# K held in SBUF and W1 streamed from HBM, in a fused attention and FFN kernel on eight cores

## The chip, the cores and the metric

The kernel runs on all 8 cores of one Trainium2 chip. Every core runs the same program on its own share of the batch, and no core waits for another. The metric is the device time of the slowest core, in microseconds.

## What is computed

One layer over x of shape 16 x 4096 x 1024 (f32). `SEQ` is 4096, D is 1024 and FF is 4096.

```python
xn = _layernorm(x)                                  # over the last axis
Q = xn @ Wq + bq;  K = xn @ Wk + bk;  V = xn @ Wv + bv
S_ = jnp.tril(Q @ K^T) / 32                         # zeros, not -inf, above the diagonal
A = softmax(S_);  attn = einsum('bqk,bql->bql', A, V)   # row sum of A, times V
t(W) = clip(round(W / max(mean|W|, 1e-8)), -1, 1)       # ternary weights
ffn = gelu(xn @ t(W1).T + b1) @ t(W2).T + b2
out = x + attn + ffn
```

The attention output is V times the row sum of A, so K is needed only for the scores of Q against all earlier keys, and no K or V of another row enters the output itself.

## The kernel before

A core has two sequences of 4096 rows. It works on super-tiles of 256 rows: `NST` = 16 a sequence, `NSUP` = 32 in all; g is the index of a super-tile in its sequence. Everything is written in program order through an `Emitter`, which keeps for every named buffer the semaphore value of its last write and of its reads since, and puts the waits that follow in front of each operation. Each engine's queue is in that order. All instructions are recorded from one helper (L676; DMA issues of SP wait at L673), so the rows are read by the names of the tiles.

**Order.** Layer norm and attention of super-tiles 0 and 1; `emit_prep`; then for each super-tile `emit_ln_finish(sup)`, `emit_ffn(sup - 1)`, `emit_attn(sup)`.

**`emit_prep`** reads W1 and W2 (f32, 1 MB tiles, SP queue) twice: once for the mean of their absolute values (ScalarE), once to make ternary bf16 tiles (VectorE: two compares into `t1v` and `t2v`, a subtraction), which TensorE transposes and VectorE copies from PSUM. The transposed W1 stays in SBUF, in `w1t_sb` (64 KB a partition). The transposed W2 goes to HBM (`w2t`), in 16 writes that GpSimd's queue issues.

**`emit_attn`** transposes the normalized rows into `xnt`, makes Q (`qt`) and K (`ktcur`, this super-tile's only): 64 matmuls of 256 columns each. GpSimd's queue writes `ktcur` to HBM (`kthbm`). For the scores, SP's queue brings all earlier K back in chunks of 512 keys (`load_ktchunk`, two DMAs of 512 KB in rows of 512 B for a chunk) into a double buffer `ktbuf`. A chunk takes 2 x 8 matmuls of 512 columns into `ps_s`, and ScalarE takes the exponentials and their sum (`term`). There are (g + 1) // 2 chunks; the first two loads are issued ahead of the loop, the load of chunk c + 2 after the matmuls of chunk c. Both DMAs of a chunk write the key `ktbuf:{cb}`, so the second is issued when the first has landed. Then come three groups of 128 keys from `ktcur`.

**`emit_ffn`** makes V (`emit_v`, twice 2 x 8 matmuls of 512 columns), and then runs over 32 slices f of FF: `emit_h(f)` is 8 matmuls of 256 columns with `w1t_sb` as weights and a gelu into `hT`, `emit_o2(f)` is 4 matmuls of 512 columns with `w2buf`. W2 comes in 16 chunks of two slices (512 KB each, rows of 2 KB), in a double buffer. The order on TensorE is v(0) h(0) h(1) v(1), then o2(f-2) h(f) for f = 2..31, and o2(30) o2(31). The load of chunk m + 2 is written after o2(2m + 1):

```python
for f in range(2, NFT):
    emit_o2(f - 2)
    if (f - 2) % 2 == 1 and (f - 2) // 2 + 2 < 16:
        load_w2chunk((f - 2) // 2 + 2)
    emit_h(f)
```

The functions that the change touches, and what calls them:

Of the kernel before, what the change touches and what calls it, by code (L numbers as in the profile page):

```python
# [101 lines left out]
def build_program(nc, B, SEQ):  # L102
# [18 lines left out]
    out_h = nc.dram_tensor("out", [ROWS, D], F32, kind="ExternalOutput")  # L121
    kthbm = nc.dram_tensor("kthbm", [B * NST * 8 * 128, 256], BF16, kind="Internal")
    w1tern_h = nc.dram_tensor("w1tern", [FF, D], BF16, kind="Internal")
    w2tern_h = nc.dram_tensor("w2tern", [D, FF], BF16, kind="Internal")
    w2t_h = nc.dram_tensor("w2t", [FF, D], BF16, kind="Internal")
# [54 lines left out]
    s_x = [em.sem("s_x0"), em.sem("s_x1")]  # L180
    s_kt = [em.sem(f"s_kt{i}") for i in range(4)]
# [3 lines left out]
    s_ktw = em.sem("s_ktw")  # L185
    s_ow = [em.sem("s_ow0"), em.sem("s_ow1")]
# [41 lines left out]
    def emit_prep():  # L228
# [60 lines left out]
        for tt in range(16):  # L289
            buf, bkey = pB(tt % 2), pkeys[tt % 2][0:2]  # L290
            DMA("sync", s_pl[tt % 4],
                buf.rearrange("p (two c) -> p two c", two=2),
                w1_h.ap()[tt * 256:(tt + 1) * 256, :].rearrange("(two p) c -> p two c", p=128),
                writes=bkey)
            wtv, wtk = tern_tile(buf, bkey[0], 0, 1, tt % 2)
            grp = []
            for u in range(2):
                for j in range(NJ):
                    k = u * NJ + j
                    grp.append(("transpose",  # L300
                                (psqk_bf[:, k * 128:(k + 1) * 128],
                                 wtv[:, u * 1024 + j * 128:u * 1024 + (j + 1) * 128],
                                 ident[:]), {}))
            E("tensor", None, None, group=grp, reads=wtk + ["ident"],
              writes=["psqk:0", "psqk:1"])
            for u in range(2):
                E("vector", "tensor_copy",
                  (w1t_sb[:].rearrange("p (j f) -> p j f", j=NJ)[:, :, (tt * 2 + u) * 128:(tt * 2 + u + 1) * 128],
                   psqk_bf[:, u * 1024:(u + 1) * 1024].rearrange("p (j c) -> p j c", j=NJ)),
                  reads=["psqk:0", "psqk:1"], writes=["w1t"])  # L310

        for qq2 in range(2):
            for j in range(NJ):
# [7 lines left out]
                for fs in range(16):  # L321
# [102 lines left out]
    def emit_attn(sup):  # L424
# [5 lines left out]
        for i in range(2):  # L430
            grp = []
            for j in range(NJ):
# [9 lines left out]
              reads=[f"psqk:{i}"], writes=[xntk])  # L442
        for wsb, wkey, bias_sb, bias_key, dest, destkey in (
                (wq_sb, "wq", bql, "bql", qt, "qt"),
                (wk_sb, "wk", bkl, "bkl", ktcur, "ktcur")):
            for mj in range(NJ):
                bank = mj % 2
                ps = ps_qk[:, bank * 512:bank * 512 + 256]
                grp = []
                for ki in range(NJ):  # L450
                    grp.append(("matmul",
                                (ps, wsb[:, ki * D + mj * 128:ki * D + (mj + 1) * 128],
                                 xntv[:, ki * 256:(ki + 1) * 256]),
                                {"start": ki == 0, "stop": ki == NJ - 1}))
                E("tensor", None, None, group=grp,
                  reads=[wkey, xntk], writes=[f"psqk:{bank}"])
                E("scalar", "activation",
                  (dest[:, mj * 256:(mj + 1) * 256], ps, AF.Identity),
                  {"bias": bias_sb[:, mj:mj + 1]},
                  reads=[f"psqk:{bank}", bias_key], writes=[destkey])  # L460
        base = (b * NST + g) * 8 * 128
        DMA("gpsimd", s_ktw,
            kthbm.ap()[base:base + 1024, :].rearrange("(j p) c -> p j c", p=128),
            ktcur[:].rearrange("p (j c) -> p j c", j=NJ),
            reads=["ktcur"], writes=[f"kthbm:{b}:{g}"])
        nch = (g + 1) // 2
        def load_ktchunk(c):
            cb = c % 2
            nsup_in = 2 if 2 * c + 1 < g else 1
            for gg in range(nsup_in):  # L470
                cbase = (b * NST + 2 * c + gg) * 8 * 128
                DMA("sync", s_kt[cb * 2 + gg],
                    ktbuf[:, cb * 4096:(cb + 1) * 4096].rearrange(
                        "p (j gg c) -> p gg j c", j=NJ, gg=2)[:, gg],
                    kthbm.ap()[cbase:cbase + 1024, :].rearrange(
                        "(j p) c -> p j c", p=128),
                    reads=[f"kthbm:{b}:{2 * c + gg}"],
                    writes=[f"ktbuf:{cb}"])

        for c in range(min(nch, 2)):  # L480
            load_ktchunk(c)

# [14 lines left out]
        for c in range(nch):  # L497
            cb = c % 2
# [12 lines left out]
            if c + 2 < nch:  # L511
                load_ktchunk(c + 2)
        ps = ps_qk[:, 512:512 + 128]
        grp = []
        for j in range(NJ):
            grp.append(("matmul",
                        (ps, qt[:, j * 256 + 128:j * 256 + 256],
                         ktcur[:, j * 256:j * 256 + 128]),
                        {"start": j == 0, "stop": j == NJ - 1}))
        E("tensor", None, None, group=grp, reads=["qt", "ktcur"], writes=["psqk:1"])  # L520
        term(1, ps, ["psqk:1"], 128)
        for qs in range(2):
            ps = ps_qk[:, qs * 512:qs * 512 + 128]
            grp = []
            for j in range(NJ):
                grp.append(("matmul",
                            (ps, qt[:, j * 256 + qs * 128:j * 256 + (qs + 1) * 128],
                             ktcur[:, j * 256 + qs * 128:j * 256 + (qs + 1) * 128]),
                            {"start": j == 0, "stop": j == NJ - 1}))
            E("tensor", None, None, group=grp, reads=["qt", "ktcur"], writes=[f"psqk:{qs}"])  # L530
            mv = msk[:, 0:128]
# [5 lines left out]
    def emit_ffn(sup):  # L537
# [6 lines left out]
        def load_w2chunk(k):  # L544
# [4 lines left out]
                reads=[f"w2t:{k // 8}:{j}" for j in range(NJ)], writes=[f"w2buf:{wb}"])  # L549

        load_w2chunk(0)
        load_w2chunk(1)
        def emit_h(f):
            bank = f % 2
            ps = ps_qk[:, bank * 512:bank * 512 + 256]
            grp = []
            for ki in range(NJ):
                grp.append(("matmul",
                            (ps, w1t_sb[:, ki * FF + f * 128:ki * FF + (f + 1) * 128],
                             xntv[:, ki * 256:(ki + 1) * 256]),  # L560
                            {"start": ki == 0, "stop": ki == NJ - 1}))
            E("tensor", None, None, group=grp, reads=["w1t", xntk], writes=[f"psqk:{bank}"])
            E("scalar", "activation",
# [90 lines left out]
    for sup in range(2, NSUP):  # L654
        if sup + 1 < NSUP:
# [70 lines left out]
```

How the kernel before makes its waits and increments, by code:

```python
        def go(eng):  # L670
            for waits, group, (s, amt) in lst:
                for ws, wv in waits:
                    eng.wait_ge(ws.h, wv)
                last = None
                for method, args, kwargs in group:
                    last = getattr(eng, method)(*args, **kwargs)
                if last is not None and s is not None:
                    last.then_inc(s.h, amt)
```

## Time and profile before

| | us |
|---|---|
| the two runs | 4176.68 and 4558.82, median 4367.75 |
| profiled execution, device time | 4176.49 |
| its span, on the slowest core (5) | 4175.0 |
| spans of the 8 cores | 4145.3 to 4175.0 |
| TensorE matmuls busy in the span | 3278.8 (79%) |
| DMA, mean busy share of 16 engines | about 44% |

The profile page shows for each engine how long it was busy and what it waited for, in forty slices of the span, and the chain of work that ended last. "PE" is TensorE's matmuls, "PEld" its weight loads, "DVE" VectorE, "ACT" ScalarE, "POOL" GpSimd, "SP" SyncE, which only issues DMAs here. Matmuls are pipelined: a 512-column matmul is shown with 379 ns, while the next one starts about 215 ns after it. So starts are compared, not durations. `w2buf<-w2t` reads "into w2buf, from w2t".

### The profile page before, as it was taken

The page shows a single profiled execution, that of the slowest core. Times are in us where ns is not written, and L with a number is a line of the kernel's source. Part 1 is how long each engine was busy: PE and PEld are TensorE (multiplying, and loading weights), DVE is VectorE, ACT ScalarE, POOL GpSimd, SP SyncE. Part 2 cuts the span into 40 slices and gives each one's busy share as a digit, 9 for nine tenths or more (in the row PEclk, how much of TensorE's full clock was granted, in tenths as well). Part 3 has the DMA queues.
Part 4 walks back from the last instruction along what each step waited for, and adds up shares of the span by engine and source line. Part 5 has one row for each costly group of instructions (what it writes and reads, how often), then busy time and mean ns, then how long its engine had stood idle before and what let it go on. Part 6 is the DMA issues. An engine that isn't in the chain of part 4 may idle for free.

```text
span 4175.0 us, 58968 instructions; the slowest of 8 cores (4145.3 to 4175.0 us)
## 1 busy us (share of the span) xinstructions
PE 3278.8 (79%) x21510; PEld 2049.4 (49%) x21510; DVE 610.4 (15%) x1115; ACT 1159.3 (28%) x2622; POOL 122.5 (3%) x183
## 2 busy tenths in 40 slices
PE   2112399989888888887887989998888878888788
PEld 2012256555555545544454656655555544554454
DVE  1036511111011101101010111111110110110000
ACT  1420023333232222222222333333222222322222
POOL 0000100000000000000000000000000000000000
PEclk9555599999999999999999999999999989998899
DMA  5655544444344444434534344444443434343443
GB/s 112 212 196 161 167 147 133 135 138 123 122 129 127 130 143 131 132 122 126 150 118 127 126 134 135 127 127 126 131 140 123 127 121 147 122 140 118 126 132 121
DMA packets 431642, 563.88 MB, mean 135 GB/s; under 512 B 16644, under 2 KB 262404, under 8 KB 427270
## 3 DMA queue, kind: packets, MB, share of 16 engines
q1 hardware_dynamic: 402902, 461.52, 35.4%
q0 software_dynamic: 28464, 98.58, 8.3%
q8 instruction: 185, 3.03, 0.3%
q14 instruction: 91, 0.75, 0.1%
HBM read 507.61 MB, written 58.72 MB: 136 GB/s over the span
## 4 chain that ended last, share of the span: by engine, by line
PE 63%; DMA 20%; DVE 9%; issue 4%; ACT 3%; DVEq 0%; SPq 0%; ACTq 0%; POOL 0%; POOLq 0%
PE ps_qk L676 31%; PE ps_s L676 12%; DMA ktbuf<-kthbm 10%; PE ps_o2a L676 10%; PE ps_o2b L676 9%; DMA w2buf<-w2t 6%; ACT dump L676 2%; DMA xld<-w 2%; DVE w2buf L676 2%; DVE xnbf L676 1%; DVE xnt L676 1%; DVE outst L676 1%; DVE dump L676 1%; DVE tmpst L676 1%; DVE sts L676 1%
## 5 line engine op out<-in xcount | busy, mean ns | idle before, releaser
L676 PE MATMUL ps_qk<-xnt,w1t_sb 128*128 128x256 bf16 x8192 | 1056.4, 273 | 0.0
L676 PEld LDWEIGHTS ps_qk<-xnt,w1t_sb 128*128 128x128 bf16 x8192 | 801.6, 98 | 304.3
L676 ACT ACTIVATE hT<-ps_qk,b1l 128x256 bf16<-128x256 f32 x1024 | 482.3, 474 | 1432.1 <-PE ps_qk L676 1431.7
L676 PE MATMUL ps_s<-ktbuf,qt 128*128 128x512 bf16 (+1 forms) x2048 | 509.5, 412 | 284.1 <-DMA ktbuf<-kthbm 281.2
L676 PE MATMUL ps_o2a<-w2buf,hT 128*128 128x512 bf16 x2048 | 609.1, 379 | 42.9 <-DMA w2buf<-w2t 41.3
L676 PE MATMUL ps_o2b<-w2buf,hT 128*128 128x512 bf16 x2048 | 608.9, 379 | 0.0
L676 PEld LDWEIGHTS ps_s<-ktbuf,qt 128*128 128x128 bf16 x2048 | 215.9, 108 | 569.4 <-issue 413.6
L676 PE MATMUL ps_qk<-xnt,wq_sb 128*128 128x256 bf16 x2048 | 294.1, 314 | 134.4 <-DVE xnt L676 134.2
L676 PEld LDWEIGHTS ps_qk<-xnt,wq_sb 128*128 128x128 bf16 x2048 | 218.4, 112 | 206.7 <-issue 139.7
L676 PEld LDWEIGHTS ps_o2b<-w2buf,hT 128*128 128x128 bf16 x2048 | 199.9, 98 | 242.0
L676 ACT ACTIVATE dump<-ps_s 128x512 bf16<-128x512 f32 (+1 forms) x256 | 146.0, 570 | 619.7 <-PE ps_s L676 619.7
L676 DVE TENSOR_SCALAR sts<-sts 128x1 f32<-128x1 f32 x192 | 29.0, 152 | 1549.8 <-ACT dump L676 1541.2
L676 PE MATMUL ps_s<-wv_sb,xnt 128*128 128x512 bf16 x1024 | 246.3, 384 | 0.0
L676 PEld LDWEIGHTS ps_o2a<-w2buf,hT 128*128 128x128 bf16 x2048 | 188.6, 98 | 110.9 <-issue 86.5
L676 PE MATMUL ps_qk<-xnt,wk_sb 128*128 128x256 bf16 x2048 | 236.0, 272 | 1.1 <-ACT ktcur L676 0.5
L676 DVE TENSOR_TENSOR msk<-ps_qk,trilm_sb 128x128 f32<-128x128 f32 x64 | 18.7, 292 | 1385.9 <-PE ps_qk L676 1353.0
L676 PEld LDWEIGHTS ps_qk<-xnt,wk_sb 128*128 128x128 bf16 x2048 | 182.6, 97 | 50.3 <-issue 2.6
L676 ACT ACT_TABLE_LOAD x62 | 79.5, 1283 | 458.4 <-PE ps_qk L676 377.5
L676 PE MATMUL ps_qk<-ident_sb,dump 128*128 128x128 bf16 x512 | 59.7, 309 | 183.7 <-DVE dump L676 183.7
L676 ACT ACTIVATE qt<-ps_qk,bql 128x256 bf16<-128x256 f32 x256 | 121.4, 474 | 270.9 <-PE ps_qk L676 270.7
L676 ACT ACTIVATE ktcur<-ps_qk,bkl 128x256 bf16<-128x256 f32 x256 | 121.4, 474 | 110.9 <-PE ps_qk L676 110.3
L676 PEld LDWEIGHTS ps_s<-wv_sb,xnt 128*128 128x128 bf16 x1024 | 90.2, 98 | 122.3 <-issue 32.9
(59 smaller groups left out, 1307.2 us busy)
## 6 DMA issues: line engine op xcount, KB each, us to landing
w2buf<-w2t SPq DMA_DIRECT2D x512, 512.0 KB, 3.7
ktbuf<-kthbm SPq DMA_DIRECT2D x240, 512.0 KB, 5.1
xld<-x POOLq DMA_DIRECT2D x64, 512.0 KB, 6.4
outst<-w SPq DMA_DIRECT2D x32, 1024.0 KB, 5.9
xld<-w SPq DMA_DIRECT2D x32, 1024.0 KB, 6.1
out<-outst POOLq DMA_DIRECT2D x64, 512.0 KB, 4.3
kthbm<-ktcur POOLq DMA_DIRECT2D x32, 512.0 KB, 4.5
w2t<-ktbuf POOLq DMA_DIRECT2D x16, 512.0 KB, 5.4
```

Of the source, the lines that this page charges most:

```text
L676: last = getattr(eng, method)(*args, **kwargs)
```

## The change

K of a whole sequence is kept in SBUF in `kbuf` (64 KB a partition), where ScalarE writes it directly. The HBM copy of K, its write and its reloads are gone. The SBUF space comes from `w1t_sb`: the transposed W1 now goes to HBM in `emit_prep` (16 writes of 512 KB from GpSimd's queue), and every super-tile's FFN reads it back in 16 chunks of two slices (512 KB in rows of 512 B) through a double buffer `w1buf`, on SP's queue beside the W2 chunks. In `emit_prep` the scratch buffers of the compares and the stage of W2 are other tiles, and the copy of a W1 tile out of PSUM is one of 2048 columns where there were two of 1024.

```diff
-    w1t_sb = sb("w1t_sb", [128, NJ * FF], BF16)
+    kbuf = sb("kbuf", [128, NJ * 4096], BF16)
+    w1buf = sb("w1buf", [128, 2 * 2048], BF16)
     w2buf = sb("w2buf", [128, 2 * 2048], BF16)
-    ktbuf = sb("ktbuf", [128, 2 * 4096], BF16)
-    ktcur = sb("ktcur", [128, 2048], BF16)
...
-        t1v, t1k = w2buf[:, 0:2048], ["w2buf:0"]
-        t2v, t2k = w2buf[:, 2048:4096], ["w2buf:1"]
+        t1v, t1k = qt[:], ["qt"]
+        t2v, t2k = tmpst[:], ["tmpst:0", "tmpst:1"]
...
-            for u in range(2):
-                E("vector", "tensor_copy",
-                  (w1t_sb[:].rearrange(...)[:, :, (tt * 2 + u) * 128:(tt * 2 + u + 1) * 128], ...
+            stage = w1buf[:, (tt % 2) * 2048:(tt % 2 + 1) * 2048]
+            skey = f"w1buf:{tt % 2}"
+            E("vector", "tensor_copy", (stage, psqk_bf[:, 0:2048]), ...
+            DMA("gpsimd", s_gp[tt % 4],
+                w1t_h.ap()[tt * 1024:(tt + 1) * 1024, :].rearrange("(j p) c -> p j c", p=128),
+                stage.rearrange("p (j c) -> p j c", j=NJ),
+                reads=[skey], writes=[f"w1t:{tt}"])
...
-                (wk_sb, "wk", bkl, "bkl", ktcur, "ktcur")):
+                (wk_sb, "wk", bkl, "bkl",
+                 lambda mj: kbuf[:, mj * SEQ + g * 256:mj * SEQ + (g + 1) * 256], "kbuf")):
...
-        DMA("gpsimd", s_ktw, kthbm..., ktcur..., reads=["ktcur"], writes=[f"kthbm:{b}:{g}"])
-        def load_ktchunk(c): ...
-        for c in range(min(nch, 2)):
-            load_ktchunk(c)
...
-                                 ktbuf[:, cb * 4096 + j * 512:cb * 4096 + j * 512 + w]),
+                                 kbuf[:, j * SEQ + c * 512:j * SEQ + c * 512 + w]),
...
-                  reads=["qt", f"ktbuf:{cb}"], writes=[f"pss:{qs}"])
+                  reads=["qt", "kbuf"], writes=[f"pss:{qs}"])
...
+        def load_w1chunk(k):
+            wb = k % 2
+            DMA("sync", s_w1[wb],
+                w1buf[:, wb * 2048:(wb + 1) * 2048].rearrange("p (j c) -> p j c", j=NJ),
+                w1t_h.ap()[k * 1024:(k + 1) * 1024, :].rearrange("(j p) c -> p j c", p=128),
+                reads=[f"w1t:{k}"], writes=[f"w1buf:{wb}"])
+
+        load_w1chunk(0)
+        load_w1chunk(1)
         load_w2chunk(0)
         load_w2chunk(1)
...
-                            (ps, w1t_sb[:, ki * FF + f * 128:ki * FF + (f + 1) * 128],
+                            (ps, w1buf[:, base:base + 128],
...
             if (f - 2) % 2 == 1 and (f - 2) // 2 + 2 < 16:
+                load_w1chunk((f - 2) // 2 + 2)
                 load_w2chunk((f - 2) // 2 + 2)
```

## Rows read from the trace of the kernel before

**Rows 1.** The page's chain of work that ended last, by share of the span

```profile
PE ps_qk L676 31%; PE ps_s L676 12%; DMA ktbuf<-kthbm 10%; PE ps_o2a L676 10%; PE ps_o2b L676 9%; DMA w2buf<-w2t 6%; ACT dump L676 2%; DMA xld<-w 2%; DVE w2buf L676 2%; DVE xnbf L676 1%; DVE xnt L676 1%; DVE outst L676 1%; DVE dump L676 1%; DVE tmpst L676 1%; DVE sts L676 1%
```

**Rows 2.** The waits, whole span, core 5: engine, line, waited for, us, times, longest

```profile
PE ps_s L676 <- DMA ktbuf<-kthbm: 281.2, 54, 10.5
PE ps_o2a L676 <- DMA w2buf<-w2t: 41.3, 58, 2.1
```

**Rows 3.** Timeline, TensorE, attention with g = 8: start us, us, group

```profile
3029.79 7.07 PE L676 MATMUL ps_s<-ktbuf,qt 128*128 128x512 bf16 x32
3045.68 5.89 PE L676 MATMUL ps_s<-ktbuf,qt 128*128 128x512 bf16 x24 [8.82 <-DMA ktbuf<-kthbm]
```

**Rows 4.** Stretches on core 5, columns in the first line

```profile
core 5: us, PE busy (x) PEld busy (x) DVE busy (x) ACT busy (x) POOL busy (x), PEclk, DMA share, GB/s
110.00:250.00 140.00, 5.63 (x62) 4.63 (x59) 4.10 (x13) 66.43 (x83) 2.00 (x3) 0.54 0.67 231
262.00:378.00 116.00, 29.84 (x256) 26.03 (x256) 76.89 (x79) 0.00 (x0) 0.00 (x0) 0.50 0.43 145
3070.00:3110.00 40.00, 39.92 (x276) 26.66 (x275) 0.00 (x0) 10.91 (x23) 0.00 (x0) 1.00 0.45 152
3110.00:3120.00 10.00, 9.13 (x63) 5.87 (x62) 0.00 (x0) 2.37 (x5) 0.00 (x0) 1.00 0.60 180
```

**Rows 5.** Groups by form: shape, count, busy us, mean ns, idle before

```profile
L676 PE MATMUL ps_s<-ktbuf,qt 128*128 128x512 bf16 x1792 | 474.2, 429 | 268.1 <-DMA ktbuf<-kthbm 267.1 <-ACT dump L676 0.7 <-PE ps_s L676 0.2
```

**Rows 6.** Tile ktbuf, its matmuls: duration ns min/median/max, first and last start

```profile
L676 PE MATMUL ps_s<-ktbuf,qt x2048: 269/379/634, 112.0 to 4096.8; 128*128 128x512 bf16 x158, 128*128 128x256 bf16 x29
```

**Rows 7.** Timeline, ScalarE, last copy of K

```profile
3030.10 0.47 ACT L676 ACTIVATE ktcur<-ps_qk,bkl 128x256 bf16<-128x256 f32 x1 [0.40 <-PE ps_qk L676]
```

**Rows 8.** Timeline, TensorE, FFN: an undisturbed stretch, and a late load

```profile
3078.73 0.59 PE L676 MATMUL ps_o2a<-w2buf,hT 128*128 128x512 bf16 x2
...
3079.60 1.04 PE L676 MATMUL ps_qk<-xnt,w1t_sb 128*128 128x256 bf16 x8
...
3082.21 0.59 PE L676 MATMUL ps_o2a<-w2buf,hT 128*128 128x512 bf16 x2
...
3114.39 1.04 PE L676 MATMUL ps_qk<-xnt,w1t_sb 128*128 128x256 bf16 x8
3116.30 0.59 PE L676 MATMUL ps_o2a<-w2buf,hT 128*128 128x512 bf16 x2 [0.87 <-DMA w2buf<-w2t]
```

**Rows 9.** Timeline, SP's queue: issue of that late load

```profile
3111.16 0.36 SPq L676 DMA_DIRECT2D w2buf<-w2t  x1
```

**Rows 10.** DMA issues, that load: count, KB, us to landing

```profile
w2buf<-w2t SPq DMA_DIRECT2D x1, 512.0 KB, 5.0
```

**Rows 11.** The page's DMA issues: count, KB each, median us to landing

```profile
w2buf<-w2t SPq DMA_DIRECT2D x512, 512.0 KB, 3.7
ktbuf<-kthbm SPq DMA_DIRECT2D x240, 512.0 KB, 5.1
```

**Rows 12.** Timeline, SP's queue: a W2 load with a K load behind it

```profile
3001.07 0.36 SPq L676 DMA_DIRECT2D w2buf<-w2t  x1
3001.53 0.41 SPq L676 DMA_DIRECT2D ktbuf<-kthbm  x1
```

**Rows 13.** DMA issues in 3001 to 3002 (those two loads)

```profile
w2buf<-w2t SPq DMA_DIRECT2D x1, 512.0 KB, 3.9
ktbuf<-kthbm SPq DMA_DIRECT2D x1, 512.0 KB, 5.2
```

**Rows 14.** DMA issues in 262 to 378, pass over W1

```profile
xld<-w SPq DMA_DIRECT2D x8, 1024.0 KB, 4.9
```

**Rows 15.** DMA issues in 110 to 250, pass for the means

```profile
outst<-w SPq DMA_DIRECT2D x15, 1024.0 KB, 6.1
xld<-w SPq DMA_DIRECT2D x15, 1024.0 KB, 6.4
```

**Rows 16.** The stretch 110 to 250 on core 1

```profile
110.00:250.00 140.00, 3.94 (x40) 3.18 (x37) 11.02 (x25) 68.15 (x80) 1.15 (x3) 0.52 0.78 259
```

More of the change, by code:

```diff
@@ L121, in build_program @@
     out_h = nc.dram_tensor("out", [ROWS, D], F32, kind="ExternalOutput")
-    kthbm = nc.dram_tensor("kthbm", [B * NST * 8 * 128, 256], BF16, kind="Internal")
-    w1tern_h = nc.dram_tensor("w1tern", [FF, D], BF16, kind="Internal")
-    w2tern_h = nc.dram_tensor("w2tern", [D, FF], BF16, kind="Internal")
+    w1t_h = nc.dram_tensor("w1t_hbm", [FF * NJ * 128 // 256, 256], BF16, kind="Internal")
     w2t_h = nc.dram_tensor("w2t", [FF, D], BF16, kind="Internal")
@@ L180, in build_program @@
     s_x = [em.sem("s_x0"), em.sem("s_x1")]
-    s_kt = [em.sem(f"s_kt{i}") for i in range(4)]
+    s_w1 = [em.sem("s_w10"), em.sem("s_w11")]
     s_w2 = [em.sem("s_w20"), em.sem("s_w21")]
@@ L298, in emit_prep @@
                 for j in range(NJ):
[L299 removed]
+                    k = j * 2 + u
                     grp.append(("transpose",
@@ L305, in emit_prep @@
               writes=["psqk:0", "psqk:1"])
-            for u in range(2):
-                E("vector", "tensor_copy",
-                  (w1t_sb[:].rearrange("p (j f) -> p j f", j=NJ)[:, :, (tt * 2 + u) * 128:(tt * 2 + u + 1) * 128],
-                   psqk_bf[:, u * 1024:(u + 1) * 1024].rearrange("p (j c) -> p j c", j=NJ)),
-                  reads=["psqk:0", "psqk:1"], writes=["w1t"])
+            stage = w1buf[:, (tt % 2) * 2048:(tt % 2 + 1) * 2048]
+            skey = f"w1buf:{tt % 2}"
+            E("vector", "tensor_copy", (stage, psqk_bf[:, 0:2048]),
+              reads=["psqk:0", "psqk:1"], writes=[skey])
+            DMA("gpsimd", s_gp[tt % 4],
+                w1t_h.ap()[tt * 1024:(tt + 1) * 1024, :].rearrange("(j p) c -> p j c", p=128),
+                stage.rearrange("p (j c) -> p j c", j=NJ),
+                reads=[skey], writes=[f"w1t:{tt}"])
         for qq2 in range(2):
@@ L442, in emit_attn @@
               reads=[f"psqk:{i}"], writes=[xntk])
-        for wsb, wkey, bias_sb, bias_key, dest, destkey in (
-                (wq_sb, "wq", bql, "bql", qt, "qt"),
-                (wk_sb, "wk", bkl, "bkl", ktcur, "ktcur")):
+        for wsb, wkey, bias_sb, bias_key, dest_fn, destkey in (
+                (wq_sb, "wq", bql, "bql",
+                 lambda mj: qt[:, mj * 256:(mj + 1) * 256], "qt"),
+                (wk_sb, "wk", bkl, "bkl",
+                 lambda mj: kbuf[:, mj * SEQ + g * 256:mj * SEQ + (g + 1) * 256], "kbuf")):
             for mj in range(NJ):
@@ L457, in emit_attn @@
                 E("scalar", "activation",
-                  (dest[:, mj * 256:(mj + 1) * 256], ps, AF.Identity),
+                  (dest_fn(mj), ps, AF.Identity),
                   {"bias": bias_sb[:, mj:mj + 1]},
                   reads=[f"psqk:{bank}", bias_key], writes=[destkey])
[L461 to L465, printed above, removed]
-        nch = (g + 1) // 2
[L467 to L478, printed above, removed]
-        for c in range(min(nch, 2)):
-            load_ktchunk(c)
+        nch = (g + 1) // 2
         state = [{"n": 0} for _ in range(2)]
@@ L517, in emit_attn @@
                         (ps, qt[:, j * 256 + 128:j * 256 + 256],
-                         ktcur[:, j * 256:j * 256 + 128]),
+                         kbuf[:, j * SEQ + g * 256:j * SEQ + g * 256 + 128]),
                         {"start": j == 0, "stop": j == NJ - 1}))
-        E("tensor", None, None, group=grp, reads=["qt", "ktcur"], writes=["psqk:1"])
+        E("tensor", None, None, group=grp, reads=["qt", "kbuf"], writes=["psqk:1"])
         term(1, ps, ["psqk:1"], 128)
@@ L527, in emit_attn @@
                             (ps, qt[:, j * 256 + qs * 128:j * 256 + (qs + 1) * 128],
-                             ktcur[:, j * 256 + qs * 128:j * 256 + (qs + 1) * 128]),
+                             kbuf[:, j * SEQ + g * 256 + qs * 128:j * SEQ + g * 256 + (qs + 1) * 128]),
                             {"start": j == 0, "stop": j == NJ - 1}))
-            E("tensor", None, None, group=grp, reads=["qt", "ktcur"], writes=[f"psqk:{qs}"])
+            E("tensor", None, None, group=grp, reads=["qt", "kbuf"], writes=[f"psqk:{qs}"])
             mv = msk[:, 0:128]
@@ L554, in emit_h @@
             bank = f % 2
+            wb1 = (f // 2) % 2
             ps = ps_qk[:, bank * 512:bank * 512 + 256]
@@ L557, in emit_h @@
             for ki in range(NJ):
+                base = wb1 * 2048 + ki * 256 + (f % 2) * 128
                 grp.append(("matmul",
-                            (ps, w1t_sb[:, ki * FF + f * 128:ki * FF + (f + 1) * 128],
+                            (ps, w1buf[:, base:base + 128],
                              xntv[:, ki * 256:(ki + 1) * 256]),
                             {"start": ki == 0, "stop": ki == NJ - 1}))
-            E("tensor", None, None, group=grp, reads=["w1t", xntk], writes=[f"psqk:{bank}"])
+            E("tensor", None, None, group=grp, reads=[f"w1buf:{wb1}", xntk], writes=[f"psqk:{bank}"])
             E("scalar", "activation",
```

10 lines of the change are left out of this document (3 added, 7 removed).

## The prediction, made before the changed kernel ran

> **What bounds the kernel now.** I read the chain of work that ended last first [rows 1]. TensorE leads it. Two DMA streams stand out beside it: K coming back for the scores (10%) and W2 (6%). A share of the chain is not yet a price, because work of TensorE may run beside a transfer. So I went on to the waits [rows 2]: TensorE stood still 281.2 us, in 54 waits, for reloaded K, and 41.3 us for W2. The reader is to see the difference in kind. The K waits are long (up to 10.5 us), since the two DMAs of a chunk go out one after the other; those for W2 are short. The timeline of a super-tile with g = 8 shows where they are: two chunks were there ahead of time and ran in 7.07 us, then TensorE waited 8.82 us [rows 3]. In the FFN TensorE has no gaps: over 3070 to 3110 it was busy 39.92 of 40 us, at a granted clock of 1.00, which is the level of 2.4 GHz [rows 4]. So the K waits are all there is to gain, and the FFN is where there is nothing to spare.
>
> **What goes.** (a) The K waits: -281.2 us [rows 2]. (b) The slow matmuls behind them. The score matmuls of 512 columns average 429 ns [rows 5]; their median is 379 and the longest 634 ns [rows 6]. I take these as the two clock levels. Then (429 - 379) / (634 - 379) = 0.20 of 1792, some 350 matmuls, ran at the lower level of 1.2 GHz, and 512 columns take 213 ns more there: -75 us. That they ran slow because TensorE had stood idle is my reading; if the clock stays low for another reason, this term is nothing. (c) GpSimd's queue loses the write of K, and with it a wait for ScalarE's last K copy; the loads of x behind it leave earlier, at the start of the attention. Nothing waits for them, so I take nothing.
>
> **What is added outside the FFN.** (d) The key of `kbuf` is one name, written last by this super-tile's eighth K copy. So the first score group, which needed only `qt` and old K, now waits for that copy. It ended at 3030.10 + 0.47 [rows 7], the first scores started at 3029.79 [rows 3]: 0.8 us. All 30 super-tiles with g of at least 1 pay it: +24 us. The copies themselves are as before, ScalarE to SBUF. (e) `emit_prep` gets 16 more writes to HBM, issued by GpSimd, which is idle there, and each has two tiles' time to land. The copy from PSUM covers the same columns in one instruction where two were. Nothing taken; if the writes did hold VectorE, it would be once per tile, 16 times.
>
> The profiled execution's device time is 4176.5 us, 1.5 more than its span of 4175.0. Without any price for the W1 stream: 4176.5 - 281.2 - 75 + 24 = **3844 us**. I leave the 41.3 us of W2 waits in.
>
> **What the W1 stream costs.** Two slices of FF, one chunk, take TensorE 3082.21 - 3078.73 = 3.48 us, and one group (h or o2) 0.87 [rows 8]. Each chunk now needs 512 KB of W1 and 512 KB of W2, 301 GB/s, where 152 flowed [rows 4].
>
> How early must a load go out? In SP's queue the order is w1(m+2), w2(m+2), w1(m+3). w2(m+2) leaves after o2(2m+1); w1(m+3) waits for h(2m+3), the next group, and so leaves 0.87 us behind it. Each has five groups of TensorE, 4.35 us, until its data is wanted. What of that is usable can be read from one late load: issued at 3111.16 [rows 9], landing after 5.0 us [rows 10], it pushed the next o2 from 0.87 behind the h before it to 1.91 [rows 8], that is 1.04 us late. So a landing within 5.0 - 1.04 = 3.96 us costs nothing. A W2 load has a median of 3.7 [rows 11], just inside. A W1 load in rows of 512 B has K's reload as its nearest relative: 5.1 us [rows 11].
>
> If W1 takes L, a double buffer turns once in two chunks, and L - 3.96 is lost once per two chunks. A super-tile has 16 chunks; numbers 0 and 1 are loaded during the attention and number 2 leaves ahead of the second V. Chunks 3, 5, ... 15 are seven losses. Over 32 super-tiles the price is 32 x 7 x (L - 3.96) = 224 us for each us of L. Everything hangs on L, so I bound it.
>
> - Lower: a K load 0.46 us behind a W2 load [rows 12] landed at 3001.53 + 5.2 = 3006.73, the W2 load at 3001.07 + 3.9 = 3004.97 [rows 13]; the second of two takes 1.76 us more. With W2 at its 3.7 and W1 issued 0.87 later, L = 3.7 + 1.76 - 0.87 = 4.6: +143 us.
> - Upper: all cores read at once. The same 1 MB loads take 4.9 us in the pass over W1, where core 5 moves 145 GB/s [rows 4, 14], and 6.1 to 6.4 us in the pass for the means, at 231 GB/s [rows 4, 15]. That is 1.35 us more for 1 MB, and a chunk's two loads are 1 MB: L = 5.95, +446 us.
>
> The FFN will run near 250 GB/s, so load is nearer to the upper case, but cores in their attention read little, about a third of the time, if they drift apart. I take the middle, L = 5.3: 224 x 1.34 = +300 us. A check: two chunks then take 2 x 3.48 + 1.34 = 8.30 us, 253 GB/s, between the 231 of core 5 and the 259 of core 1, the most that a long stretch shows [rows 4, 16]. The FFN's gaps would be about 1.3 us in 8; the stretch with the 0.87 us gap, 3110 to 3120, kept a clock of 1.00 [rows 4], and I take no loss of clock.
>
> Sum: 3844 + 300 = 4144, say **4145 us**, 0.8% under the profiled execution. The median of the two runs shown, 4367.75, is the mean of 4176.68 and 4558.82; the profiled execution agrees with the first of them, and it is that level that I forecast against.
>
> The Trainium skill (HBM Reference, Specifications) gives a core of a pair about 358 GB/s when both stream; by it 301 GB/s would fit and the time be 3844. No stretch here shows more than 259 [rows 16]. Its section Latency has HBM access ten times slower under high load; the step from 4.9 to over 6 us [rows 14, 15] agrees in sign.
>
> **The rivals.**
>
> - *The stream is hidden.* The W1 load lands within 4.2 us. For it: engines are only 0.45 busy in the FFN and a core's own two loads fit end to end into 3.48 us (1.76 us for the second). Against: K's median of 5.1 us, and five groups of lead. Time 3844 to 3900. Chance 0.10.
> - *Middle*, the forecast: L between 4.2 and 5.8, 3900 to 4260, chance 0.72. It is a trade of long waits in the attention for short regular ones in the FFN.
> - *The cores' reads choke each other, and the FFN is bound by HBM.* If 231 GB/s is all that a core gets [rows 4], a chunk takes 1.0486 MB / 231 = 4.54 us, 1.06 more, and 14 late chunks of 32 super-tiles make +475: 4320 us, slower. It decides for slower by over 2% below about 238 GB/s, or from L = 5.8. For it: all cores run in the same rhythm, and the pass for the means had a DMA share of only 0.67 to 0.78 at these rates [rows 4, 16], so it may not have been a ceiling, which speaks against. Chance 0.15.
> - *The attention does not speed up as a whole*: scores stay at the lower clock, +75 us: 4220. Chance 0.03.
>
> **How the numbers follow.** Two per cent, about what a measurement of this kernel can tell from no change, is 84 us: faster means under 4093 (L under 5.07), slower over 4260 (L over 5.8). Half of the middle's range lies under 4093, but its weight is above the centre of it, since L = 5.3 is likeliest: 0.28 of its 0.72 is faster, 0.42 the same, 0.02 slower. With the rivals: faster 0.38, same 0.45, slower 0.17. The range 3950 to 4300 takes in both bounds of L (3987 and 4290) and leaves out the hidden stream and the worst of the choking, some 2 in 10 together.
>
> **What would show it.** The waits of the changed kernel should have no K reload, and `ps_s` matmuls should average near 379 ns. Instead `ps_qk` should wait for `w1buf` some 200 times or more, about 300 us in all. The W1 loads should land after 5.3 us (median), and W2 loads later than 3.7. The FFN should grow by about 9 us a super-tile. A W1 median under 4.6 us, or W2 waits that outweigh W1's, would prove the sum wrong; a granted clock that falls inside the FFN would be a cost that I left out.

## The result, and the profile after

The changed kernel takes as long as the one before, to within half a per cent. Over the undisturbed runs the ratio of its time to the time before is **1.0045, 95% interval 1.0028 to 1.0061**: a median of 4194 us (14 runs) against 4178 (11 runs). The forecast was 4145, with 4176.5 before. The other runs, some of either kernel, had the cores of one or both dies at a lower clock for a while; the median of 20 runs of the changed kernel, 4203.2, holds seven of them, and from here on only undisturbed runs are compared.

The sum barely moved, but its parts did. First the chain that ended last in the profiled execution, which answers to [rows 1]; the first line is by engine.

```profile
PE 51%; DMA 30%; DVE 9%; issue 6%; ACT 3%; DVEq 0%; ACTq 0%; SPq 0%; POOL 0%; POOLq 0%
PE ps_qk L666 28%; DMA w1buf<-w1t_hbm 26%; PE ps_s L666 14%; PE ps_o2a L666 5%; PE ps_o2b L666 4%; ACT dump L666 3%; DMA outst<-w 2%; DVE tmpst L666 2%; DVE xnbf L666 1%; DVE xnt L666 1%; DVE qt L666 1%; DVE outst L666 1%; DVE sts L666 1%; DVE dump L666 1%; DVE xbfres L666 1%
```

K's reload, 10% before, is gone, and a W1 load has come in with 26%. The waits of the slowest core (6) answer to [rows 2]:

```profile
PE ps_qk L666 <- DMA w1buf<-w1t_hbm: 228.3, 295, 2.9
...
PE ps_o2a L666 <- DMA w2buf<-w2t: 59.5, 89, 2.1
...
PE ps_s L666 <- ACT kbuf L666: 23.1, 30, 0.8
```

281.2 us of waits in 54 pieces have become 228.3 us in 295 pieces. The waits for W2 grew from 41.3 to 59.5. The last line of the three is the wait for this super-tile's own K copies that the new key `kbuf` brings: 23.1 us where 24 were forecast.

The timeline of TensorE in the attention of a super-tile with g = 14 shows what [rows 3] lacked: all seven chunks of scores in one piece, with only the 0.77 us for the K copy ahead of them.

```profile
2086.33 24.33 PE L666 MATMUL ps_s<-kbuf,qt 128*128 128x512 bf16 x112 [0.77 <-ACT kbuf L666]
```

112 matmuls in 24.33 us is 0.217 us each, the higher clock level. The groups by form say the same over the whole span, and answer to [rows 5] (count, busy us, mean ns, idle before):

```profile
L666 PE MATMUL ps_qk<-xnt,w1buf 128*128 128x256 bf16 x8192 | 1065.8, 274 | 234.2 <-DMA w1buf<-w1t_hbm 228.3 <-PE ps_o2b L666 4.2
...
L666 PE MATMUL ps_o2a<-w2buf,hT 128*128 128x512 bf16 x2048 | 614.5, 382 | 61.6 <-DMA w2buf<-w2t 59.5
...
L666 PE MATMUL ps_s<-kbuf,qt 128*128 128x512 bf16 x1792 | 391.4, 379 | 22.2 <-ACT kbuf L666 21.6 <-ACT dump L666 0.6
```

The score matmuls of 512 columns have a mean of 379 ns where it was 429. But the o2 matmuls, at 379 in all of the kernel before, now have 382, and h 274 where it was 273. That small rise is taken up below. The loads, with their median from issue to landing, answer to [rows 11]:

```profile
w1buf<-w1t_hbm SPq DMA_DIRECT2D x512, 512.0 KB, 5.4
w2buf<-w2t SPq DMA_DIRECT2D x512, 512.0 KB, 4.7
```

The landing of W1, on which "everything hangs" in the prediction, is 5.4 us; 5.3 was forecast.

Adding up the timeline of core 1 over its 32 super-tiles (from the first matmul of V to the end of the last o2, and the rest between them) gives the balance of the change. The last two columns are of kernels that come below.

| core 1, us | before | after | K half alone | three buffers, 4 KB rows |
|---|---|---|---|---|
| FFN, 32 super-tiles | 2152.5 | 2449.5 | 2135.8 | 2113.0 |
| between the FFNs, 31 times | 1500.4 | 1158.7 | 1168.6 | 1168.7 |

Outside the FFN core 1 gained 342 us, and its FFNs lost 297. In this one execution it is 45 us faster than before; over the 14 undisturbed runs its mean span is 4149 us, 10 under its 4159 before. Over the eight cores of the profiled execution the FFNs grew by 301 to 354 us over the K half alone, 328 in the mean. The kernel is not faster, since the slowest core counts, and the cores have drifted apart:

```profile
core 0: 4157.3 us, clock 0.929
core 1: 4100.3 us, clock 0.933
...
core 4: 4104.9 us, clock 0.933
...
core 6: 4176.2 us, clock 0.928
...
die 0 (median of its cores): 4131.6 us, clock 0.933
die 1 (median of its cores): 4142.0 us, clock 0.930
```

Over the undisturbed runs of the changed kernel the mean span of all cores is 4161.6 us and that of the slowest 4193.1; for the kernel before (seven runs beside the first experiments) it was 4159.6 and 4174.9. The mean core is where it was; the slowest is 18 us later. The profiled execution is the fastest of the 14: its cores have a mean of 4135.7 us, where those of the other 13 have 4156.9 to 4176.3.

### The profile page after: what moved, and what is told of

The parts are those of the page before. It is cut to its first block, busy times and chain, and to the rows that moved or that the text cites. A ratio compares the mean times of both kernels' runs of the same rounds, so it can differ in the third digit from the quotient of the medians.

```text
span 4176.2 us, 60322 instructions; the slowest of 8 cores (4100.3 to 4176.2 us)
## 1 busy us (share of the span) xinstructions
PE 3286.3 (79%) x21510; PEld 2012.7 (48%) x21510; DVE 612.1 (15%) x1099; ACT 1159.1 (28%) x2622; POOL 111.6 (3%) x167
## 4 chain that ended last, share of the span: by engine, by line
PE 51%; DMA 30%; DVE 9%; issue 6%; ACT 3%; DVEq 0%; ACTq 0%; SPq 0%; POOL 0%; POOLq 0%
PE ps_qk L666 28%; DMA w1buf<-w1t_hbm 26%; PE ps_s L666 14%; PE ps_o2a L666 5%; PE ps_o2b L666 4%; ACT dump L666 3%; DMA outst<-w 2%; DVE tmpst L666 2%; DVE xnbf L666 1%; DVE xnt L666 1%; DVE qt L666 1%; DVE outst L666 1%; DVE sts L666 1%; DVE dump L666 1%; DVE xbfres L666 1%
## 5 line engine op out<-in xcount | busy, mean ns | idle before, releaser
L666 PE MATMUL ps_qk<-xnt,w1buf 128*128 128x256 bf16 x8192 | 1065.8, 274 | 234.2 <-DMA w1buf<-w1t_hbm 228.3
L666 PEld LDWEIGHTS ps_qk<-xnt,w1buf 128*128 128x128 bf16 x8192 | 780.5, 98 | 626.9 <-issue 407.3
L666 PE MATMUL ps_o2a<-w2buf,hT 128*128 128x512 bf16 x2048 | 614.5, 382 | 61.6 <-DMA w2buf<-w2t 59.5
L666 PE MATMUL ps_s<-kbuf,qt 128*128 128x512 bf16 (+1 forms) x2048 | 421.9, 366 | 26.8 <-ACT kbuf L666 23.1
L666 PEld LDWEIGHTS ps_s<-kbuf,qt 128*128 128x128 bf16 x2048 | 197.2, 98 | 248.6 <-issue 38.3
L666 ACT ACTIVATE kbuf<-ps_qk,bkl 128x256 bf16<-128x256 f32 x256 | 121.4, 474 | 110.1 <-PE ps_qk L666 109.9
```

The costliest lines, as they stand in the source:

```text
L666: last = getattr(eng, method)(*args, **kwargs)
```

## The experiments

Each ratio is to the kernel before, run on the same chip, with a 95% interval where there is one. Experiments 1 to 4 ran on one chip, 5 to 8 on a second, 9 to 11 on a third and 12 on a fourth; the changed kernel's own runs were made apart from them.

**1. The K half alone.** The reloads of W1 are left out, the rest is the changed kernel.

```diff
             if (f - 2) % 2 == 1 and (f - 2) // 2 + 2 < 16:
-                load_w1chunk((f - 2) // 2 + 2)
                 load_w2chunk((f - 2) // 2 + 2)
```

> The changed kernel without the W1 loads of chunks 2 to 15 in each FFN: the FFN computes with the stale chunks 0 and 1, so this is the K half of the change by itself, and its output is not the reference's. Theory (the two halves add, K gives what its waits and slow matmuls cost, W1 costs its late landings): the base of the sum, 3844 us, between 3820 and 3870; the FFN of a super-tile 66 to 68 us, no waits for w1buf. Rival (the attention did not gain what the sum says, and that is why the result is 50 us over the forecast): 3890 or more.

Measured: ratio 0.9148 (0.9123 to 0.9173), 3821 us, from two undisturbed runs, 3815 and 3826. That is the base of the sum, forecast as 3844. The waits that are left in the FFN and ahead of the scores:

```profile
PE ps_o2a L665 <- DMA w2buf<-w2t: 30.8, 45, 1.7
...
PE ps_s L665 <- ACT kbuf L665: 23.1, 30, 0.8
```

The base came out 23 us under its forecast. Some 12 us of these lie in the FFN, which shrank as well (by 12 us in the mean of the eight cores, by 17 on core 1): W2 is late less often (30.8 us here, 41.3 in [rows 2]). That the K reloads, this core's or another's, had made it late was not tried apart. Between the FFNs the eight cores gained 340 us in the mean, where the terms of the attention made 332. What the W1 stream costs is therefore 4194 - 3821 = 373 us on the slowest core, and 4161.6 - 3808.3 = 353 us in the mean of all cores. The forecast had 300.

**2. The W1 half alone**: the kernel before, K written out and reloaded, with W1 streamed as in the changed one.

```diff
-    w1t_sb = sb("w1t_sb", [128, NJ * FF], BF16)
+    w1buf = sb("w1buf", [128, 2 * 2048], BF16)
...
+                load_w1chunk((f - 2) // 2 + 2)
                 load_w2chunk((f - 2) // 2 + 2)
```

> The kernel before with the W1 half of the change alone: W1 streamed in two buffers, K still written to HBM and reloaded. If the halves add: 4180 + (4195 - 3845) = 4530 us, from 4490 to 4570. If both streams get in each other's way (the K reloads stand ahead of the next FFN's first W1 and W2 loads in SP's queue, and the other core's K reloads fall into this core's FFN): over 4600. If W1's cost depends on what K's removal freed: clearly less than 4490.

Measured: ratio 1.0862 (1.0827 to 1.0897), 4537 us; 4530 was expected from adding the halves. Both sets of waits stand side by side, each with its own size:

```profile
PE ps_s L692 <- DMA ktbuf<-kthbm: 285.3, 49, 10.9
PE ps_qk L692 <- DMA w1buf<-w1t_hbm: 234.4, 300, 2.8
PE ps_o2a L692 <- DMA w2buf<-w2t: 62.1, 95, 2.4
```

The two halves add up: before, plus what W1 costs with K resident (4194 - 3820 = 374), is 4551, and the measured 4537 has an interval of 15 us to either side. An interaction of more than some 30 us is out.

**3. Four buffers for W1.**

```diff
-    w1buf = sb("w1buf", [128, 2 * 2048], BF16)
+    w1buf = sb("w1buf", [128, 4 * 2048], BF16)
...
-            if (f - 2) % 2 == 1 and (f - 2) // 2 + 2 < 16:
-                load_w1chunk((f - 2) // 2 + 2)
+            if (f - 2) % 2 == 1 and (f - 2) // 2 + 4 < 16:
+                load_w1chunk((f - 2) // 2 + 4)
```

> The changed kernel with four buffers for W1 (chunk m + 4 is loaded where chunk m + 2 was); same bytes, same rows, W2 in two buffers as before. Theory of the landing time (L of 5.4 us against 3.96 us of slack; no shortage of bandwidth): the slack grows by 7 us, the W1 waits go, W2's remain or grow: 3860 to 3960 us, w1buf waits under 30 us. Rival, bandwidth (a core gets some 250 GB/s when all read): the FFN cannot be faster than its bytes, 4120 us or more, and the waits move from w1buf to w2buf.

Measured: ratio 0.9593 (0.9573 to 0.9613), runs of 4002 to 4012 us, between the two expectations. The waits for w1buf are gone altogether; those for W2 are these, with the landings:

```profile
PE ps_o2a L667 <- DMA w2buf<-w2t: 188.6, 206, 3.2
```

```profile
w1buf<-w1t_hbm SPq DMA_DIRECT2D x512, 512.0 KB, 5.9
w2buf<-w2t SPq DMA_DIRECT2D x512, 512.0 KB, 5.0
```

I had named W2's waits and not priced them. At 5.0 us W2 is now 1.0 us over the 3.96 that it may take, where W1 had been 1.4 over; its lateness had been hidden behind W1's waits.

**4. W1 read from SBUF.** Each W1 load copies 512 KB of `wq_sb` in the same pieces, so only the source is not HBM.

```diff
-                w1t_h.ap()[k * 1024:(k + 1) * 1024, :].rearrange("(j p) c -> p j c", p=128),
-                reads=[f"w1t:{k}"], writes=[f"w1buf:{wb}"])
+                wq_sb[:, (k % 4) * 2048:(k % 4 + 1) * 2048].rearrange("p (j c) -> p j c", j=NJ),
+                reads=["wq"], writes=[f"w1buf:{wb}"])
```

> The changed kernel with each W1 load reading 512 KB of wq_sb in SBUF instead of HBM, in the same pieces of 512 B, at the same place in SP's queue: its W1 is wrong data, so its output is not the reference's. Theory (L is raised by HBM shared with the other cores; bytes from HBM are halved in the FFN): L falls from 5.4 to about 4.6 us, the time to 3844 + 224 x 0.64 = about 3990 us, 3950 to 4040, and W2 loads return to 3.7 us. Rival (the core's own DMA engines and the W2 load ahead of it in the queue make L): L stays at 5.2 to 5.5 and the time within 40 us of 4195.

Measured: 4011 us in the one undisturbed run; no interval.

```profile
w1buf<-wq_sb SPq DMA_DIRECT2D x512, 512.0 KB, 4.3
w2buf<-w2t SPq DMA_DIRECT2D x512, 512.0 KB, 4.0
```

With HBM out of half of the traffic both loads land sooner, W1 after 4.3 us (4.6 was expected), W2 after 4.0 (3.7 was). The time lies inside the expected 3950 to 4040, but by two errors: the formula of the prediction, 224 us for each us beyond 3.96, gives 76 us for 4.3, and the kernel lies 190 us over the K half alone (167 in the mean of the cores). The landing was forecast too long and the price of it too low. A median is the wrong number to put in: on core 0 chunks 3 to 15 have a median of 4.4 us here and a mean of 4.7.

**5. W1 in rows of 4 KB** instead of 512 B.

```diff
-    w1t_h = nc.dram_tensor("w1t_hbm", [FF * NJ * 128 // 256, 256], BF16, kind="Internal")
+    w1t_h = nc.dram_tensor("w1t_hbm", [16 * 128, 2048], BF16, kind="Internal")
...
-                w1t_h.ap()[k * 1024:(k + 1) * 1024, :].rearrange("(j p) c -> p j c", p=128),
+                w1t_h.ap()[k * 128:(k + 1) * 128, :],
```

> The changed kernel with W1 laid out in HBM so that a partition's part of a chunk is one row of 4 KB (128 rows a load where there were 1024 of 512 B); same bytes, same buffers, same place in the queue. Theory (L is set by a transfer behind the W2 load and by HBM that the other cores share; rows matter little): L falls by 0.2 to 0.4 us, at 224 us for each us that is 45 to 90 us, the time 4105 to 4150. Rival (the 512 B rows make the landing late): L falls to 4.6 us or less, the time under 4040.

Measured: ratio 0.9713 (0.9657 to 0.9769), runs of 4073 to 4097 us, between the two expectations. Beside the changed kernel that is 108 us less by the medians and 138 us less by the ratios (45 to 90 were expected). The two differ because this chip ran the kernel before in 4189 to 4217 us, and the changed kernel with all its cores was not run on it.

```profile
w1buf<-w1t_hbm SPq DMA_DIRECT2D x512, 512.0 KB, 5.0
w2buf<-w2t SPq DMA_DIRECT2D x512, 512.0 KB, 4.5
```

The median fell by 0.4 us, the most that was expected, and by either count the time fell by more than 224 us for each us.

**6. Three buffers for W1 and three for W2**, rows of 512 B; and **7.** the same with rows of 4 KB.

```diff
-    w1buf = sb("w1buf", [128, 2 * 2048], BF16)
-    w2buf = sb("w2buf", [128, 2 * 2048], BF16)
+    w1buf = sb("w1buf", [128, 3 * 2048], BF16)
+    w2buf = sb("w2buf", [128, 3 * 2048], BF16)
...
-            if (f - 2) % 2 == 1 and (f - 2) // 2 + 2 < 16:
-                load_w1chunk((f - 2) // 2 + 2)
-                load_w2chunk((f - 2) // 2 + 2)
+            if (f - 2) % 2 == 1 and (f - 2) // 2 + 3 < 16:
+                load_w1chunk((f - 2) // 2 + 3)
+                load_w2chunk((f - 2) // 2 + 3)
```

> The changed kernel with three buffers for W1 and three for W2, rows of 512 B as before. Each load has 7.4 us to land instead of 3.96. Theory (only the landing counts): almost no load is later than that, TensorE does not wait in the FFN, time 3815 to 3870, close to the 3821 of the kernel without W1 loads. Rival (a ceiling near 280 GB/s when all cores read): a chunk takes 3.74 us instead of 3.48 and the time is 3950 or more, with landings growing to 7 us.

> Both: three buffers each and W1 in rows of 4 KB. If the landings are hidden at three buffers already, rows change nothing more: within 15 us of the kernel with three and three and 512 B rows. If bytes or packets bind there, it is faster than that one by 30 us or more.

Measured: 0.9174 (0.9135 to 0.9213), 3853 to 3868 us, as the theory had it, and 0.8999 (0.8958 to 0.9040), 3782 to 3787 us. TensorE's waits for W1 in the FFN, of 6 and then of 7:

```profile
PE ps_qk L667 <- DMA w1buf<-w1t_hbm: 45.6, 51, 1.6
```

```profile
PE ps_qk L667 <- DMA w1buf<-w1t_hbm: 3.8, 7, 1.1
```

In the kernel with 4 KB rows TensorE never waits for W2 and 3.8 us in all for W1. A stretch of its FFN on core 4 (length, busy us by engine, clock, DMA share, GB/s) is to be read beside the 152 GB/s of [rows 4]:

```profile
1825.00:1865.00 40.00, 39.66 (x276) 26.58 (x274) 0.00 (x0) 10.87 (x23) 0.00 (x0) 1.00 0.92 293
```

Twice the bytes flow, at full pace of TensorE. So the rival "choked by HBM" is out, and the rate of 231 to 259 GB/s in [rows 4, 16] was no ceiling. With 512 B rows the landings have grown with the pace:

```profile
w1buf<-w1t_hbm SPq DMA_DIRECT2D x512, 512.0 KB, 6.7
w2buf<-w2t SPq DMA_DIRECT2D x512, 512.0 KB, 6.2
```

and a few are later than even three buffers allow: the 45.6 us of waits above. So the condition of my first case for 7 (landings hidden already) did not hold. Rows of 4 KB are worth 70 us more; in the mean of the eight cores it is 66, of which 55 lie in the FFNs and 11 ahead of the first FFN, in the stretch in which W1 is written out.

**8. Four cores**, and **9. one core**, **10. two cores** alone with the changed kernel. The cut shows the edit of 9; 8 has `range(0, ncores, 2)` and cores `[0, 2, 4, 6]`, 10 has `range(2)` and `[0, 1]`.

```diff
-    for c in range(ncores):
+    for c in range(1):
...
-    res = run_bass_kernel_spmd(nc, in_maps, core_ids=list(range(ncores)))
+    res = run_bass_kernel_spmd(nc, in_maps, core_ids=[0])
```

> The changed kernel, the same program, on cores 0, 2, 4 and 6 alone; the other half of the batch is left out (its output is a copy), so the output is not the reference's. The work of a core is the same. Theory (the core that shares HBM with this one raises L): W1 lands after about 4.3 us (median) instead of 5.3, W2 after 3.7 instead of 4.6, the time falls to 3850 to 3990. Rival (the core's own queue and engines make L): L and the time of a core are as with eight, 5.2 to 5.4 us and about 4165.

> The changed kernel, the same program, on one core alone with its own two sequences; the rest of the batch is left out (copies of the same output), so the output is not the reference's. If another core's reads raise the landing: W1 after 4.2 to 4.7 us (median; 4.5 is what a W2 load of 3.6 us and 1.7 us more for the second of two give), W2 after 3.6, span 3830 to 3980. If the core's own queue, engines and memory make it: W1 after 5.2 to 5.5, W2 after 4.6, span about 4165.

> The same on two cores, the rest of the batch left out. If the two share what they read from: landings as with eight cores, W1 5.2 to 5.5 us and W2 4.6, spans about 4165. If it takes more cores than two: landings between those of one core and these.

Measured, 8: one undisturbed run, 4187 us, spans from 4127 to 4186 us, W1 after 5.2 to 5.5 us: as with eight cores, and not the 3850 to 3990 of the first case. But the trace calls its cores 0 to 3. Whether they sat one to a pair or two by two is not shown, so it tells only that the other four cores do not matter. 9: 4046 us, ratio 0.9649 (0.9607 to 0.9690). 10: ratio 0.9999 (0.9975 to 1.0024). The landings of one core alone, then those of core 0 of two:

```profile
w1buf<-w1t_hbm SPq DMA_DIRECT2D x512, 512.0 KB, 5.0
w2buf<-w2t SPq DMA_DIRECT2D x512, 512.0 KB, 4.2
```

```profile
w1buf<-w1t_hbm SPq DMA_DIRECT2D x512, 512.0 KB, 5.3
w2buf<-w2t SPq DMA_DIRECT2D x512, 512.0 KB, 4.6
```

Neither expectation of 9 was met: most of the late landing is there with one core alone. A second core adds 0.3 to 0.4 us to it, and 120 us to the mean span of the cores (4044 to 4164 us); eight cores add no more that can be seen. The Trainium skill (HBM Reference, Specifications) says that the two cores of a domain share its bandwidth. The step from one core to two, and none from two to eight, would agree with that if cores 0 and 1 are such a pair, which no run here shows; experiment 8 would speak against it if its four cores sat in four pairs.

**11. W2 left out**: the loads of W2 chunks 2 to 15 are dropped, W1 has the queue for itself.

```diff
                 load_w1chunk((f - 2) // 2 + 2)
-                load_w2chunk((f - 2) // 2 + 2)
```

> The changed kernel on eight cores without the W2 loads of chunks 2 to 15 in each FFN (stale W2, so the output is not the reference's); the W1 loads are alone in the queue, 150 GB/s. If the W2 load ahead of it and the doubled traffic make L: W1 lands after 3.9 to 4.2 us (median), the time 3810 to 3890. If rows of 512 B are late by themselves: L stays above 4.8, the time 4020 or more.

Measured: ratio 0.9285 (0.9240 to 0.9329), 3891 to 3896 us, just over the first expectation.

```profile
w1buf<-w1t_hbm SPq DMA_DIRECT2D x512, 512.0 KB, 4.0
```

A W1 load by itself lands after 4.0 us, on eight cores and in rows of 512 B. That is 0.04 us over 3.96, 9 us by the formula, and yet the kernel takes 73 us more than the K half alone. The steps of the landing are then 4.0 without the W2 stream; 5.0 with it on one core; 5.3 to 5.4 with a second core. With both streams on eight cores and W1 read from SBUF it was 4.3 (experiment 4), so the source of the load counts as well as the second stream.

**12. Three buffers for W2, two for W1.**

```diff
-    w2buf = sb("w2buf", [128, 2 * 2048], BF16)
+    w2buf = sb("w2buf", [128, 3 * 2048], BF16)
...
+            if (f - 2) % 2 == 1 and (f - 2) // 2 + 3 < 16:
+                load_w2chunk((f - 2) // 2 + 3)
```

> The changed kernel with a third buffer for W2 and still two for W1. TensorE's waits for w2buf in the changed kernel are 59.5 us. If waits can be added up, they vanish and the time is 1.0045 less 0.014, a ratio of 0.990 to the kernel before. Theory (in the FFN the chain of W1's double buffer sets the pace, and a W2 wait only takes over what W1 would have waited a group later): working the group-by-group recurrence of the FFN with the landings measured in the changed kernel gives 334 us of loss with three W2 buffers against 346 with two on core 0, 347 against 352 on core 6; so 5 to 12 us less, a ratio of 1.000 to 1.005, with the w2buf waits under 10 us and the w1buf waits grown by 45 to 60 us.

Measured: 4162 us in the one undisturbed run, beside 4177 to 4194 of the kernel before on that chip: about 0.994, without an interval. That lies between the 0.990 of waits that add up and the 1.000 to 1.005 of the theory. Core 0 of the changed kernel, and then of this one:

```profile
PE ps_qk L666 <- DMA w1buf<-w1t_hbm: 228.7, 291, 3.1
...
PE ps_o2a L666 <- DMA w2buf<-w2t: 56.3, 87, 2.8
```

```profile
PE ps_qk L667 <- DMA w1buf<-w1t_hbm: 291.2, 301, 4.4
```

W2's 56.3 us vanished, and W1's waits rose by 62.5; on the other seven cores they rose by 44 to 98. The waits did as the theory says. The time does not settle it: the mean over the cores is 4143.2 us, above the 4135.7 of the changed kernel's profiled execution and below the 4156.9 to 4176.3 of its other undisturbed runs, which were on another chip. Waits of two streams that feed the same loop are not added up; whether the third buffer gains some 10 or some 40 us stays open.

## Why the prediction was right or wrong

**The attention (terms a, b and d): right.** -281.2 - 75 + 24 = -332 was forecast; core 1's timeline shows -342. No score matmul of 512 columns ran longer than 379 ns any more, which bears out that the slow ones came from the standstill.

**The landing of W1: right by size, and half by luck.** L = 5.3 was the middle between 4.6 and 5.95. Both bounds rested on a reading that did not hold. The lower took the two loads of a chunk to be end to end in the queue, 4.6; one core alone has 5.0. The upper gave the other cores 1.35 us; they give 0.3 to 0.4. The errors met in the middle.

**The price of the landing: the step that failed.** "L - 3.96 is lost once per two chunks ... 32 x 7 x (L - 3.96)" has the right form and wrong numbers in it. I worked the FFN's order group by group afterwards, with 0.87 us for a group and a load issued 0.24 us after the group it waits for. What it needs besides is how soon after its landing a load can be used, and here the traces show what the prediction had missed. The o2 group that waited for a W2 load starts 0.14 us after the landing. The h group that waited for a W1 load starts 0.24 us after it (median of the 265 waits over 0.3 us on core 0 of the changed kernel; the same on cores 1 and 6). So the 3.96 us, which were read from one late W2 load, hold for W2; for W1 they are 3.86. W1's chunk holds the weights of its matmuls and W2's chunk does not; that this makes the difference was not tried.

With that the price on core 0 follows in steps. The formula gives 300. W1's own 3.86 makes it 321. Core 0's median of 5.35 instead of 5.3 makes it 332. The mean of its loads, 5.44, instead of the median makes it 353, and all its landings one by one make it 354: what had to go in was the mean, and the scatter around it (a standard deviation of 0.59 us) adds nothing more. W2's late loads bring it to 364. W2 alone costs 34 us in the K half alone, which the base has already, and that leaves 330. The lower clock, below, adds 20: 350. Measured, core 0's FFNs grew by 2497.5 - 2145.0 = 352.5 us over the K half alone. On core 1 the same working gives 304 + 7 against 313.7, on core 6 332 + 20 against 353.7.

This recurrence is a calculation, not an experiment. But it can be held against every trace here: over the 87 cores of the changed kernel and the twelve experiments the FFNs take from 2111 to 2522 us, and with its loss and the lower clock taken off they all take 2106 to 2117. Experiment 12 is the one place where it was put on record ahead of a run, still with one delay of 0.15 us for both streams. The waits moved as it says. The time, forecast at a ratio of 1.000 to 1.005, came out at 0.994, in one run. With both delays the recurrence still gives only 5 to 10 us less for the third W2 buffer on cores 0 and 6. So the experiment bears out the waits and leaves the size of the gain open.

**"I take no loss of clock": wrong, and small.** In the FFN of 1129 to 1216 us, the timeline of core 6 has three waits close behind each other, 0.89, 1.38 and 0.63 us, and then groups that take twice their time:

```profile
1149.78 1.03 PE L666 MATMUL ps_qk<-xnt,w1buf 128*128 128x256 bf16 x8 [0.89 <-DMA w1buf<-w1t_hbm]
...
1153.93 0.59 PE L666 MATMUL ps_o2a<-w2buf,hT 128*128 128x512 bf16 x2 [1.38 <-DMA w2buf<-w2t]
...
1155.58 1.71 PE L666 MATMUL ps_qk<-xnt,w1buf 128*128 128x256 bf16 x8 [0.63 <-DMA w1buf<-w1t_hbm]
1157.09 1.06 PE L666 MATMUL ps_o2a<-w2buf,hT 128*128 128x512 bf16 x2
1157.94 1.06 PE L666 MATMUL ps_o2b<-w2buf,hT 128*128 128x512 bf16 x2
1158.79 1.24 PE L666 MATMUL ps_qk<-xnt,w1buf 128*128 128x256 bf16 x8
1159.87 0.59 PE L666 MATMUL ps_o2a<-w2buf,hT 128*128 128x512 bf16 x2
```

```profile
1149.00:1155.00 6.00, 3.79 (x24) 2.21 (x24) 0.00 (x0) 0.95 (x2) 0.00 (x0) 1.00 0.97 235
1155.00:1160.00 5.00, 4.42 (x21) 2.72 (x22) 0.00 (x0) 0.47 (x1) 0.00 (x0) 0.66 0.47 136
1160.00:1166.00 6.00, 4.37 (x29) 2.54 (x26) 0.00 (x0) 1.43 (x3) 0.00 (x0) 1.00 0.89 233
```

The second block holds three stretches around them; the third number from the end is the granted clock: 1.00, then 0.66, then 1.00 again. The pair of o2 matmuls takes 1.06 us where it takes 0.59. Such a group of waits is the rarer case. The clock fell to the level of 1.2 GHz in twelve places of core 6's FFNs, for a few groups each time, and in nine of them right after a single wait of about 1.9 us or more. But not each such wait did it: of the two first lines here the one was followed by full pace, the other by the lower level.

```profile
1166.28 1.03 PE L666 MATMUL ps_qk<-xnt,w1buf 128*128 128x256 bf16 x8 [1.92 <-DMA w1buf<-w1t_hbm]
...
2012.02 1.41 PE L666 MATMUL ps_qk<-xnt,w1buf 128*128 128x256 bf16 x8 [2.02 <-DMA w1buf<-w1t_hbm]
2013.23 1.06 PE L666 MATMUL ps_o2a<-w2buf,hT 128*128 128x512 bf16 x2
```

Such places cost 20 to 24 us on cores 0, 5 and 6 and 7 us on core 1; the K half alone has none, and with three buffers there is at most one on any core. This is the 382 ns of the o2 group above. The wait of 0.87 us in the kernel before had left the clock alone [rows 4, 8], and from that one row I had concluded for all. No experiment took the clock away by itself.

**The slowest core: not thought of.** The forecast worked on one core and was set against the slowest. In the profiled execution before, the eight lay within 30 us; in the changed kernel's within 76. In the means of the undisturbed runs the slowest is 31.5 us over the average, where it was 15.3, and 10.3 in the K half alone. That is 16 us which no core's sum contains. (The kernel before has 17 to 27 on the three other chips, so part of such a difference is the chip's.)

**The balance.** Forecast 3844 + 300 = 4144. Measured 3821 + 353 in the mean of the cores + 20 because the slowest counts = 4194. The base gained 23, the price lost 53, and the slowest core 20. The gain that I forecast, 32 us, was the difference of two terms of 332 and 300, and smaller than the error in the price alone, so its sign could not be had from this sum.

**The rivals.** The hidden stream fell in this kernel, but is what happens with three buffers. The choked stream fell with experiments 6 and 7. In the words of the section on what would show it: w1buf waits "some 200 times or more, about 300 us" were 295 times and 228 us. The view counts a wait from the modelled end of the matmul before, some 0.17 us less than the start is late (0.87 and 1.04 in [rows 8]), so they are about 278 us; W2's waits grew by 18, and the lower clock took some 20. Further, W2 landed later than 3.7 (4.7); the FFN grew by "about 9 us" a super-tile: 9.3 on core 1, 10.6 on core 0. The "granted clock that falls inside the FFN" was named there as a cost left out, and was one.

## What to carry to other kernels

When a resident operand is turned into a stream, compare the mean landing of its loads, not the median, with the time between issue and need that the number of buffers gives, and read the delay from landing to use for that stream and not for another one. One more buffer for each stream (here 8 KB a partition in all) turned no gain into 8%, and with rows of 4 KB into 10%. Two streams in one loop are counted together: the later hides the other's waits, and removing one alone moves them. And where the slowest of several cores is the metric, regular small waits cost more than their mean, as they spread the cores.

## What the runs showed of the hardware

- The median landing of a 512 KB load from HBM on SP's queue, W1 in rows of 512 B: 4.0 us without the other stream, 5.0 with it, 5.3 to 5.4 with a second core at work, and 5.1 to 5.4 with eight.
- Delay from a landing to the start of the matmul that waited for it: 0.24 us for W1, whose chunk holds the matmul's weights, 0.14 us for W2, whose chunk holds its moving side.
- Rows of 4 KB instead of 512 B: the landing of W1 went from 5.4 to 5.0 us with two buffers each, and from 6.7 to 5.6 on core 1 with three; the time fell by 2.6 to 3.3% there and by 2% with three buffers. Why was not tried.
- In the FFN TensorE's granted clock fell to the level of 1.2 GHz for a few groups at a time: on core 6 nine times right after one wait of about 1.9 us or more, three times after shorter ones close behind each other. Another wait of 1.92 us, and one of 0.87 us in the kernel before, left it alone.
- The cores are not alike under this load. In the undisturbed runs of the changed kernel cores 0, 2, 4 and 6 take 4171 us in the mean and cores 1, 3, 5 and 7 4152; with rows of 4 KB 4068 and 4048; with W1 read from SBUF 4001 and 3949 (one run). With four W1 buffers, or three of each, the two groups lie within 2 us. For the kernel before they lie within 4 us on three chips, and on the fourth the second group is 12 us later. The cause was not tried.
